# Folding the rest of stage D, the output product, the second normalisation and half of the routing into the attention's steps

**Profiler page.** The page is one execution under the profiler, slowest core; times in us unless marked ns, Lnnn a source line. Parts: engine busy times, 40 slices in busy tenths (PEclk is TensorE's granted clock), DMA queues, the critical chain, the costliest instruction groups (busy, mean ns, idle before and its releaser), DMA issues.

```text
span 676.0 us, 12608 instructions
## 1 busy us (share of the span) xinstructions
PE 525.8 (78%) x3786; PEld 298.8 (44%) x3787; DVE 408.1 (60%) x1087; ACT 320.4 (47%) x553; POOL 280.7 (42%) x320
## 2 busy tenths in 40 slices
PE   0757565865577769999999999997736899989994
PEld 0424453432334433344444444444636366555663
DVE  4257688899587777667877777742864322222221
ACT  1859576641245540455655555574212344433441
POOL 0335522653158870233444434454226166622222
PEclk9979786887877775599999999999965699999997
DMA  7000060000013565022231221104002233121200
GB/s 220 0 0 1 18 280 1 0 1 1 0 34 93 137 151 148 2 73 74 51 87 57 66 75 48 48 3 187 1 32 94 71 99 93 60 79 53 58 27 10
DMA packets 35656, 42.82 MB, mean 63 GB/s; under 512 B 6799, under 2 KB 29970, under 8 KB 34848
## 3 DMA queue, kind: packets, MB, share of 16 engines
q1 hardware_dynamic: 30272, 34.40, 17.6%
q0 software_dynamic: 2752, 6.32, 2.7%
q10 hardware_dynamic: 2592, 1.61, 0.8%
HBM read 24.44 MB, written 17.99 MB: 63 GB/s over the span
## 4 chain that ended last, share of the span: by engine, by line
PE 48%; issue 16%; DVE 14%; POOL 9%; SPq 4%; ACT 3%; DMA 2%; DVEq 2%; POOLq 0%; ACTq 0%
PE ps L1355 10%; PE ps L1261 7%; PE ps L1209 6%; PE ps L1371 4%; POOL XN L519 3%; PE ps L1229 3%; PE ps L1364 3%; PE ps L1143 3%; PE ps L1272 3%; SPq L386 2%; PE ps L1217 2%; POOL rv L501 2%; PE ps L1226 2%; SPq L407 2%; PE ps L1325 2%
## 5 line engine op out<-in xcount | busy, mean ns | idle before, releaser
L995 DVE TENSOR_REDUCE M<-ps 128x2 f32<-128x512 f32 (+1 forms) x192 | 125.9, 684 | 43.6 <-PE ps L1209 41.7
L730 ACT ACTIVATE Pt<-ps 128x1024 f32<-128x1024 f32 x96 | 98.1, 1025 | 76.0 <-PE ps L1217 75.2
L544 POOL TENSOR_SCALAR_AFFINE_SELECT Pt<-Pt 128x512 f32<-128x512 f32 (+1 forms) x96 | 75.5, 787 | 129.1 <-ACT Pt L730 129.1
L1098 DVE TENSOR_TENSOR gv<-tr,ps 128x512 f32<-128x512 f32 x38 | 26.1, 687 | 98.9 <-ACT tr L768 98.9
L1209 PE MATMUL ps<-stack_k,stack_q 48*128 48x256 bf16 (+1 forms) x512 | 82.1, 265 | 0.0
L1355 PE MATMUL ps<-stack_q,stack_k 128*128 x152 | 75.4, 620 | 1.8 <-ACT stack_k L762 1.8
L1217 PE MATMUL ps<-stack_q,stack_k 50*128 50x128 bf16 (+1 forms) x512 | 73.2, 254 | 0.0
L586 POOL DMA_INDIRECT out<-stack_k x38 | 37.5, 987 | 81.2 <-DVE stack_k L1108 79.6
L1261 PE MATMUL ps<-Pt,Vx 128*32 128x128 f32 (+1 forms) x1024 | 63.3, 342 | 4.9 <-ACT xs L721 4.0
L1178 PE MATMUL ps<-ga,W_qk 128*128 128x512 f32 x64 | 42.4, 822 | 21.4 <-DVE mix L964 17.3
L1130 PE MATMUL ps<-ident,xs 128*128 128x128 f32 x128 | 23.1, 311 | 33.0 <-ACT xs L662 17.1
(11 more groups left out here) (153 smaller groups left out, 993.2 us busy)
## 6 DMA issues: line engine op xcount, KB each, us to landing
qk_parts<-Pt SPq DMA_DIRECT2D x64, 96.0 KB, 2.2
stack_k<-sorted_rows SPq DMA_DIRECT2D x38, 128.5 KB, 2.1
stack_q<-qk_parts SPq DMA_DIRECT2D x32, 96.0 KB
stack_k<-qk_parts SPq DMA_DIRECT2D x32, 96.0 KB
sorted_rows<-stack_q SPq DMA_DIRECT2D x2, 1285.0 KB, 9.6
sorted_rows<-stack_q SPq DMA_DIRECT2D x2, 1156.5 KB, 7.1
X<-in_x SPq DMA_DIRECT2D x8, 256.0 KB, 7.5
stack_q<-qk_parts SPq DMA_DIRECT2D x32, 64.0 KB
```

The costliest lines, as they stand in the source:

```text
L544: pool.affine_select(part, part, pattern=[[0, 2 * nh], [1, P]], compare_op=ALU.is_ge, fill=zero, base=0, channel_multiplier=-1).then_inc(s ...
L730: nc.scalar.activation(Pt[:, (NG * u + g) % PTS, :].rearrange("p (k n) -> p k n", k=2), ps[:, 2 + 2 * (g % 2):4 + 2 * (g % 2), :], ACT.Exp ...
L995: dve.tensor_reduce(to, src, AX_X, ALU.max).then_inc(s_max.sem, 1)
```

**Old kernel.**

| what | before |
|---|---|
| median of 3 runs | 678.01 us (676.92 to 678.79) |
| profiled execution | 677.73 us, span 676.0 us |
| TensorE busy | 525.8 us (78%) |
| VectorE busy | 408.1 us (60%) |
| ScalarE busy | 320.4 us (47%) |
| GpSimd busy | 280.7 us (42%) |
| mean granted TensorE clock | 0.871 |

**Task.**

```python
# x: 16 x 256 x 128, f32; n(x) = layernorm(x) without weights
x = x + A(n(x)); x = x + B(n(x)); x = x + C(n(x)); x = x + L1_ffn(n(x))
# A: u = n + scan(sigmoid gates of rmsnorm(n) @ W_in) @ W_out      B: n @ weight.T + pooled(n) @ disha
# C: n + (R * (S * first + K) * V) @ Wo, from a token-shifted layernorm, S a scan over time
# L1_ffn(x), with x = n(x) as it comes in:
h = layernorm(x, ln1_w, ln1_b); h = causal depthwise conv of 3 taps over time
q, k, v = split(h @ attn_w)                                        # stage D: 16 heads of 8
q = q * cos + rotate_half(q) * sin; k = k * cos + rotate_half(k) * sin
scores = where(causal, q @ k.T / sqrt(8), -1e30)                   # attention: 16 sequences of 256
x = x + (softmax(scores) @ v) @ proj_w                             # stage F: the output product
h = layernorm(x, ln2_w, ln2_b); e = argmax(h @ router_w)           # stage G: second normalisation, routing
return x + expert_e(h)                                             # 4 experts of 512, silu-gated
```

**Patch.**

- Only the first 3 chunks of stage D (DF) are computed ahead of the attention. Chunks 3 to 7 are done inside its steps, one chunk every two steps from step 1 on, piece by piece between the attention's instructions.
- Queries and keys take two matmuls of 512 columns per chunk and not four: the columns are laid out so that the halves of each head stand on other partitions.
- The output product (F) of chunk c is done in steps 2c+5 and 2c+6. The second normalisation and the routing (G) of the first 2048 tokens are done in steps 13 and 14, and their scatters stand in steps 15 to 17, between the causal cuts. What depends on the last sequences is left for steps 19 to 22, behind the attention.
- The causal mask: two more rows in the query and key stacks mask, within the score matmul, the quadrant of a diagonal block that is wholly in the future; the two 64x64 triangles are added behind the scores by two matmuls with 64 rows and 64 output partitions each.
- Each stack load stands directly behind the store that it needs. The steps are written out, without hardware loops. Pairs of PSUM banks are handed out in one fixed order over all users (pair, emptied).

The diff, cut to its core:

```diff
--- before.py
+++ after.py
@@ -39,7 +39,8 @@
 
 RUNS = ((0, 3, 0), (3, 2, 1), (5, 1, 2))
 HALF = P // 2
-SROWS = 6 * D
+PROWS = 6 * D
+SROWS = PROWS + 2
 TROWS = SROWS + 2
 HP = H // 2
 LANES = 4
@@ -127,15 +128,68 @@
 
 START = {k: [n * NCH + (n > 0) + c for c in range(NCH)] for n, k in enumerate("ABCD")}
 
-START["F"] = list(range(NCH))
-START["G"] = [c // 4 * 4 + 6 + c % 4 // 2 for c in range(NCH)]
+DF = 3
+START["D"] = START["D"][:DF]
+
+STEPS = B + 7
+
+
+def d_chunk(s, k):
+
+    c, odd = divmod(s + 5 - k, 2)
+    return c if not odd and DF <= c < NCH else None
+
+
+def f_chunk(s, k):
+
+    c, odd = divmod(s - 5 - k, 2)
+    return c if not odd and 0 <= c < NCH else None
+
+
+def g_group(s, k):
+
+    g, other = divmod(s - 13 - k, NCH)
+    return g if other == 0 and 0 <= g < GROUPS_G else None
+
+
+def pair_uses():
+
+    some = lambda *chunks: any(c is not None for c in chunks)
+    uses = [use for c in range(DF) for use in (("AB", c), ("VF", c - DF))]
+    for s in range(STEPS):
+        for g in range(NG):
+            if 0 <= s - 2 < B:
+                uses.append(("S", s - 2, g))
+            if g == 1 and some(g_group(s, 1)):
+                uses.append(("L", g_group(s, 1)))
+            if g == 1:
+                if some(d_chunk(s, 0), f_chunk(s, 0)):
+                    uses.append(("T", s))
+                if some(d_chunk(s, 1)):
+                    uses.append(("AB", d_chunk(s, 1)))
+            if g in (3, 5) and some(g_group(s, 0)):
+                uses.append(("G", g_group(s, 0), g // 2 - 1))
+            if g == 4 and some(d_chunk(s, 1), f_chunk(s, 1)):
+                uses.append(("VF", s))
+            if g == 5 and g_group(s, 1) == 0:
+                uses.append(("N", 0))
+    return uses
+
+
+USES = pair_uses()
+
+
+def pair(*use):
+
+    first = 2 + 2 * (USES.index(use) % 2)
+    return first, first + 1
 
 
 def dense(parts):
 
     steps = {}
     for n, (stage, lag, part) in enumerate(parts):
-        for c in range(NCH):
+        for c in range(len(START[stage])):
             steps.setdefault(START[stage][c] + lag, []).append((n, c, part))
     for s in sorted(steps):
         for _, c, part in sorted(steps[s], key=lambda a: a[:2]):
...
-
-        FACTORS = {"A": 15, "B": 15, "C": 15, "D": 15, "G": 14}
-        factors_at = {k: [2 * sum(FACTORS[j] for j in "ABC"[:n]) + (h + 1) * FACTORS[k] for h in range(2)]
-                      for n, k in enumerate("ABC")}
+            return s_xsC.sem, s_xsC.done(XSA0[stage] + c)
+
+
+        FACTORS = {"A": 15, "B": 15, "C": 15, "D": 15, "G": 15}
+        factors_at = {k: [2 * sum(FACTORS[j] for j in "ABCD"[:n]) + (h + 1) * FACTORS[k] for h in range(2)]
+                      for n, k in enumerate("ABCDG")}
 
 
         ONE_HOT = [6 + g * (17 + E) for g in range(GROUPS_G)]
         ROUTED = [17 + g * (17 + E) for g in range(GROUPS_G)]
+
+        def count_at(g):
+            (a, b), step = (pair("N", 0), 0) if g == 0 else ((7, 7), GT * E)
+            return [ps[:, bank, k * step:k * step + GT * E] for k, bank in enumerate((a, b))]
+
+        def emptied(*use):
+
+            n = USES.index(use)
+            if n < 2:
+                return [(s_kvC.sem, s_kvC.done(NCH - 1)), (s_sig.sem, s_sig.done(NCH - 1))]
+            kind, *which = USES[n - 2]
+            if kind == "S":
+                return [(s_exp.sem, s_exp.done(which[0], which[1] + 1))]
+            if kind == "AB":
+                return [(s_rot.sem, s_rot.done(which[0]))]
+            if kind == "G":
+                return [(s_xTG.sem, s_xTG.done(4 * which[0] + 2 * which[1] + 1))]
+            if kind == "L":
+                return [(s_lg.sem, s_lg.done(which[0]))]
+            if kind == "N":
+                return [(route_v, ROUTED[0])]
+            t, turned = which[0], kind == "T"
+            d, f = (which[0] + DF, None) if t < 0 else (d_chunk(t, 1 - turned), f_chunk(t, 1 - turned))
+            by = []
+            if d is not None:
+                by.append((s_hpD.sem, s_hpD.done(d)) if turned else (s_v.sem, s_v.done(d)))
...
 
+                sp.wait_ge(s_lo.sem, s_lo.done(c))
                 for n in range(2):
-                    sp.wait_ge(s_lo.sem, s_lo.done(c, n + 1))
                     for k in range(SPC):
                         for r in range(2):
-                            sp.dma_start(qk_dram[n, c * SPC + k, r, :, :, :].rearrange("a p t -> p a t"),
-                                         kq[HALF * r:HALF * (r + 1), u, n, :, k * T:(k + 1) * T])\
+                            first = HALF * n + HALF // 2 * r
+                            sp.dma_start(qk_dram[n, c * SPC + k, r, ::1 - 2 * n, :, :].rearrange("m p t -> p m t"),
+                                         kq[first:first + HALF // 2, u, k, :, :, :].rearrange("p a j t -> p (a j) t"))\
                               .then_inc(s_st.sems[u], 16)
 
...
                     sp.wait_ge(s_ST.sem, s_ST.done(b - LANES))
+                    s_st.wait_done(sp, b // SPC % 2, b // SPC // 2)
                 for n, stack in enumerate((QS, KS)):
                     for r in range(2):
                         for k, count, skip in RUNS:
                             part = n * skip
-                            rows = qk_dram[n, ds(b, 1), r, part:part + count, :, :]
+                            rows = qk_dram[n, b:b + 1, r, 2 * part:2 * (part + count), :, :]
...
+            def far_keys():
+
+                for n, stack in enumerate((stack_q, stack_k)):
+                    for r in range(2):
+                        rows = slice(HALF * r + PROWS, HALF * r + SROWS)
+                        sp.dma_start(stack[rows, :], far_in[n]).then_inc(far_rows, 16)
+
             def first_stacks(c, u, turn):
 
-                if c % 2:
-                    return
                 if c == 0:
                     sp.wait_ge(prep_pool, N_POOL)
                     sp.wait_ge(zeroed, 32 * GROUPS_G)
-                for k in range(2):
-                    s_st.wait_done(sp, k, c // 4)
-                load_stack(c // 2, c // 2, 0)
-
-            def other_stacks(b, u, turn):
-                if not isinstance(b, int) or b >= LANES:
-                    load_stack(b, u, turn)
+                    far_keys()
+                for b in ((0,), (1,), (2, 3))[c]:
+                    s_st.wait_done(sp, b // SPC % 2, 0)
+                    load_stack(b, b, 0)
 
             def max_rows(b, u, turn):
 
@@ -432,11 +524,16 @@
                         sp.dma_start(QS[row_:row_ + 1, u, :, :], mp[HP * r:HP * (r + 1), u, k, :])\
                           .then_inc(s_mrow.sems[u], 16)
 
-            dense([("D", 3, store_parts), ("D", 5, first_stacks)])
-
-            for u in range(2):
-                s_st.wait_done(sp, u, NCH // 2 - 1)
-            in_turn(sp, B, [(0, other_stacks), (2, max_rows)], LANES)
+            dense([("D", 3, store_parts), ("D", 3, first_stacks)])
+
+            for s in range(B + 2):
+                if LANES <= s < B:
+                    load_stack(s, s % LANES, s // LANES)
+                if s >= 2:
+                    max_rows(s - 2, (s - 2) % LANES, (s - 2) // LANES)
+                c = d_chunk(s, 4)
+                if c is not None:
...
-            for t in range(GT):
-                scatter(0, t)
+            keep_d = keep("D")
+
+            def attend(s):
+                for g in range(NG):
+                    if 0 <= s - 2 < B:
+                        cut_future(s - 2, s % 2, g)
+                    if g == 0 and f_chunk(s, 2) is not None:
+                        add_streams(f_chunk(s, 2))
+                    if g == 2 and 0 <= s - 1 < B:
+                        spread_values(s - 1, s - 1, 0)
+                    if g == 3 and d_chunk(s, 0) is not None:
+                        keep_d(d_chunk(s, 0), 0, 0)
+                    if s >= 15 and GT > 6 * (s - 15) + g:
+                        if 6 * (s - 15) + g == 0:
+                            pool.wait_ge(zeroed, 32 * GROUPS_G)
+                            pool.wait_ge(route_v, ROUTED[0])
+                        scatter(0, 6 * (s - 15) + g)
+                    if g >= 4 and d_chunk(s, 1) is not None:
+                        rotate(d_chunk(s, 1), g - 4)
+                    if g >= 4 and d_chunk(s, 2) is not None:
+                        low_parts(d_chunk(s, 2), g - 4)
+
+            for s in range(STEPS):
+                attend(s)
             pool.wait_ge(route_v, ROUTED[1])
 
...
 
-                act.wait_ge(s_xT.sem, s_xT.done(TR0["D"] + c))
-                act.wait_ge(s_mmD.sem, s_mmD.freed(c))
+                act.wait_ge(s_hpD.sem, s_hpD.done(c))
+                act.wait_ge(s_mmV.sem, s_mmV.freed(c))
                 nc.scalar.activation(hc[:, u, :].rearrange("p (s t) -> p s t", s=SPC), hp[:, u, :, 2:T + 2],
                                      ACT.Copy, scale=par("conv2")).then_inc(s_tap.sem, 1)
 
+            def high_part(c, n):
+
+                s_st.wait_freed(act, c % 2, c // 2)
```

(320 more changed lines are left out.)

372 lines of the change are left out of this document (175 added, 197 removed).

**Predicted.** It took the attention as bound by TensorE, stage D by a chain through GpSimd's adds, and the stretch before the experts by short hand-offs: 678 - 43 - 32 - 25 + 44 + 10 = 632 us, between 612 and 654.

**After the run.** Change in run time: +4.1%.

| what | after |
|---|---|
| median of 4 runs | 705.51 us (700.08 to 710.51) |
| ratio to before (677.97 us) | 1.0406, 95% interval 1.0309 to 1.0502 |
| profiled execution | 710.51 us, span 708.7 us |
| mean granted TensorE clock | 0.788 (before 0.871) |

The page of the kernel after: busy time by engine, then the busy share and the granted TensorE clock in 40 slices of 17.7 us.

A forecast was written before the change was run, and what follows sets the result against it.

The forecast's parts named there:

- Five chunks of D leave the front: Ahead of the attention: five chunks of stage D, 8.6 us each through GpSimd's adds, go, saving 43 us.
- Of the 62 us between attention and experts 30 stay: From last causal cut to first expert product: only F's last chunk and G's second half stay, so 32 us go.
- The new masks save 1.4 us per step: Attention steps: new mask matmuls use a quarter of the array, can run side by side, and save 25 us in all.
- 44 us of added TensorE work: Inside the attention: five D chunks add 20 us, seven F chunks 16 us, half of G 8 us.
- 10 us for maxima stalled by work put between them: Attention: TensorE has two score banks ahead of VectorE's maxima, so work put between maxima stalls it, 10 us added.
- The strongest way to the other side: In-order queues couple five engines, each of 19 steps grows over 5 us, about 690 us; chance of slower 0.04.

**Why the prediction was wrong.**

The forecast was 632 us, faster; the kernel took 705.5 us against 678.0 us. The main cause is TensorE's clock: the attention ran about 192 us at 1.2 GHz, against about 43 us before. Two parts of the change make it so, and each was shown by undoing it alone. With only VectorE's four rotations of a chunk moved from behind maxima 4 and 5 of a step (of the 12 row maxima, counted from 0) to behind maximum 3, the kernel took 667.2 us (38 us less) and kept the full clock from 242 to 394 us. With only the former causal masks put back it took 683.9 us (21.6 us less). With both undone, and the chains of statistics and routing dealt out among the maxima, it took 651.6 us, ratio 0.960 (0.955 to 0.965) to the kernel before. The two gains overlap: with rotations moved and chains dealt out, the former masks gave only 9.4 us. So the folding itself pays; what lost it was how it was laid in and the new masks. The step of the prediction that failed is the one that added up TensorE's work in the attention at fixed prices, a gain of 25 us for cheaper masks and 10 us for stalls, with no term for the clock.

1. *Five chunks of D leave the front, 43 us.* Right. The first exp came at 229.9 us and not at 275.8, 45.9 us earlier.

2. *Of the 62 us between attention and experts 30 stay.* Right. From the last exp to the first expert product 28.7 us passed, 34.6 us less than before. The 30 us were an estimate without a row, so the size owes something to luck.

3. *The new masks save 1.4 us per step, 25 us.* Wrong in size, and its sign in the sum was wrong too. The durations in the rows come to 3.8 us per step before overlap, and the 1.4 us were a guess that the new matmuls, on a quarter of the array each, would take about half of what was left; 1.4 us in 16 steps are 22 us besides, not 25. In the traces at full clock the next matmul starts 0.21 us after an old mask of 256 columns, and 0.18 us after the start of the pair of new ones that replaces it:

```profile
322.03 0.28 PE L1229 MATMUL ps<-masks_b,ident_b 128*128 128x256 bf16 x1
322.24 0.28 PE L1209 MATMUL ps<-stack_k,stack_q 48*128 48x256 bf16 x1
```

```profile
317.24 0.24 PE L1431 MATMUL ps<-masks_b,ident_b 64*64 64x128 bf16 x2
317.42 0.28 PE L1411 MATMUL ps<-stack_k,stack_q 50*128 50x256 bf16 x1
```

At full clock a whole step took 11.94 us with the old masks and 11.55 with the new, 0.39 us less, 6 us in 16 steps. Against it stands the clock: in a pair of kernels with all of D ahead that differ in the masks alone, both start the attention at half clock at 247 us. With the old masks the full clock was back at 284 us, with the new ones at 355 us, TensorE being busy 60.00 of the 60.00 us from 280 to 340 in the latter. They took 683.0 and 715.8 us.

4. *44 us of added TensorE work.* The size was about right, by luck in part, since only the 822 ns of D's products had a row. With the old masks, the rotations moved and the chains dealt out, the attention grew by 46 us from first to last exp. What failed is that the sum holds at full clock alone. In the pair of kernels with all of D ahead a step with neither D nor F in it took 11.55 us at full clock and 18.53 at half, so of each us at half clock 0.38 us is lost. The additional 149 us at half clock come to about 56 us by that, an estimate from these two steps, of the 81 us by which the attention missed its sum. The masks' missing gain is another 19 us.

5. *10 us for maxima stalled by work put between them.* The mechanism was right, and its price was not: I counted the waits only, and they were 11.6 us for the rotations and 4.4 us for the statistics. The clock fell at each of them. In the earliest step with rotations a wait of 2.8 us was followed by 37 us at half clock, and a later one of 2.2 us by 3 us; the wait of 4.4 us behind VectorE's chained statistics instructions was followed by 78 us at a mean clock of 0.52, with further waits of 2.3 and 3.8 us in it. With the old masks a wait of 4.6 us at the same place was followed by only 3 us at half clock, so the price of a wait hangs on the masks too. The Trainium skill, in TensorE: Matmul & The Clock Gate, section "Why this matters for your kernels", advises against idle gaps between bursts of matmuls because the clock falls behind them. The trace agrees: the clock was 0.99 from 398 to 429 us and 0.52 from 429 to 507 us, behind the wait of 4.4 us. The page of the kernel before showed the clock at 5 tenths in slices 16 and 17, where the attention begins, and I gave the clock no term.

6. *The strongest way to the other side: steps longer by 5 us through late loads or maxima behind inserted work, 690 us.* Nearest to what happened. The maxima were late; of the stack loads one was, by 6.7 us ahead of the first exp, and none behind it. First to last exp grew by 110 us in 16 sequences, 6.9 us each, most of it by the clock and not by queues. The 690 us do not follow from their own terms: 19 steps of 5 us are 95 us, which give 698 us in place of the attention's terms and 727 us on top of the sum.

With the clock kept and nothing counted for the masks, the sum for the stretch from first to last exp would be 187.4 + 44 + 10 = 241 us. The kernel with both parts undone and the chains dealt out, at a mean clock of 0.96 in this stretch, took 233.8 us there (233.2 to 467.0 us). So the costs in work were sized well enough.

What stays open: which feature of the new masks holds the clock down. They differ from the old ones in array size (64 x 64 for 128 x 128), in place (behind the scores, not ahead) and in two more rows of the score matmuls; no run changed one of these alone. Nor is it shown when they do so. With the rotations moved and the new masks kept, the full clock was back at 242 us and stayed until 394 us; it was away until 355 us where all of D was computed ahead, so that the steps held none of D's products. Dealing out the chains was not run with the rotations left where they were, so its own part is known only beside the moved rotations (6.2 us, with that half of G two steps later).

**What to carry to other kernels.**

When work is folded into a loop bound by TensorE, price a wait of TensorE not by its length but by the clock behind it, and place other engines' pieces where they wait anyway: moving four instructions forward by one or two places gave 38 us here. What frees a shared bank should stand as early as it can, and chains of small dependent instructions must be dealt out one or a few per hand-off (6.2 us here). Judge a cheaper matmul by a whole step at full clock and then by how soon the full clock returns, not by its row's duration.

**What the runs showed of the hardware that I had not expected.**

- TensorE busy 30.00 of 30.00 us, twice in a row, at a granted clock of 0.50 (all of D ahead, new masks), and at 0.94 and then 1.00 in the same stretches with full-size mask matmuls. A busy share of one is no sign of a full clock.
- With nearly the same five waits for the rotations, the clock was back after 10, 7, 3, 3 and 7 us with the former masks, and after 37, 20, 3, 10 and 7 us with the new ones, in the order of the steps.
- With the new masks a wait of 1.9 us (389.1 to 390.9 us, rotations moved and chains dealt out) was followed by 37 us at 0.50; with the former masks a wait of 2.1 us at the same place in the program was followed by none.
